# The order of the xnT eviction against the layernorm chain, and the weight split one block ahead, in a fused attention and FFN layer

## What was changed

`emit_xn_evac(i)` is emitted in iteration i itself, behind the V groups of tile i-1 and ahead of the layernorm chain of tile i+2. Before, it was emitted at the start of iteration i+1, which is behind that chain. The order on TensorE stays. In the second stage the split of block mi+1 is emitted ahead of the groups of block mi, instead of ahead of its own.

```diff
     for i in range(NT):
-        if i >= 1:
-            emit_xn_evac(i - 1)
         k.wait("te", "se", se_lnapply[i])
...
             emit_v_group(0, tc, ve_xn_evac[tc])
             emit_v_group(1, tc, ve_xn_evac[tc])
+        emit_xn_evac(i)
         if i + 2 < NT:
             emit_ln_chain(i + 2)
         if i == 1:
             emit_wsplit(0)
             emit_wsplit(1)
-    emit_xn_evac(NT - 1)
...
     xn_all = ve_xn_evac[NT - 1]
+    emit_wsplit(2)
     for mi in range(2, 8):
-        emit_wsplit(mi)
+        if mi + 1 < 8:
+            emit_wsplit(mi + 1)
         for n in range(4):
             emit_qk_group(mi, n, xn_all)
         te_wuse[mi] = k.cnt["pe"]
```

## What the kernel has to compute

```python
xn = (x - mean(x)) / sqrt(var(x) + 1e-5)           # x: (8, 2048, 1024)
q, k, v = split(einsum('bnd,ed->bne', xn, w_qkv))  # 512 features each
sim = einsum('bid,bjd->bij', q, k) * 512 ** -0.5   # causal mask
s = einsum('bnd,od->bno', softmax(sim) @ v, w_out) + b_out
g = silu(down(silu(gate(xn)) * up(xn)))            # int weights / 127, hidden 3072
return x + s * g
```

## Baseline

| | us |
|---|---|
| time, median of 2 runs | 2042.99 (2032.64 to 2053.35) |
| profiled execution, its own time | 2018.15 |
| its span, slowest core (core 1) | 2016.6 |
| TensorE matmul busy | 1672.1 (83%) |
| VectorE busy | 429.6 (21%) |
| ScalarE busy | 257.8 (13%) |
| spans of the 8 cores | 1991.2 to 2016.6 |
| mean granted TensorE clock, core 1 | 0.899 |

### Profiler output for the unedited kernel

One profiled execution on the slowest core, in us unless ns is written; L12 is line 12 of the kernel. 1 busy time (PEld: TensorE's weight loads), 2 busy tenths in 40 slices (PEclk: granted clock), 3 DMA queues, 4 the chain that ended last, 5 costly groups with the idle time before them and its releaser, 6 DMA issues.

```text
span 2016.6 us, 20532 instructions; the slowest of 8 cores (1991.2 to 2016.6 us)
## 1 busy us (share of the span) xinstructions
PE 1672.1 (83%) x7748; PEld 794.9 (39%) x7748; DVE 429.6 (21%) x740; ACT 257.8 (13%) x415; POOL 1.9 (0%) x7
## 2 busy tenths in 40 slices
PE   4657568886955288887999998999989999899996
PEld 3344343332422134443444443444434444344442
DVE  5221221111211023221222003221032210222201
ACT  2221211011111022121010010000010000100001
POOL 0000000000000000000000000000000000000000
PEclk9767778888766699998999999999989999899998
DMA  4000100001699700001333324334243342433323
GB/s 128 32 32 21 42 1 21 21 0 42 86 124 115 102 22 22 32 21 42 78 80 87 112 86 123 74 75 129 74 131 73 75 129 75 130 73 79 109 73 125
DMA packets 235969, 146.17 MB, mean 72 GB/s; under 512 B 202785, under 2 KB 211233, under 8 KB 235298
## 3 DMA queue, kind: packets, MB, share of 16 engines
q1 hardware_dynamic: 234674, 123.89, 22.7%
q0 software_dynamic: 624, 18.87, 8.4%
q10 hardware_dynamic: 576, 2.10, 0.3%
HBM read 146.94 MB, written 35.65 MB: 91 GB/s over the span
## 4 chain that ended last, share of the span: by engine, by line
PE 74%; DVE 7%; DMA 6%; ACT 4%; another core or an unknown queue 3%; issue 3%; DVEq 1%; ACTq 0%; SPq 0%
PE psA L247 49%; PE psA L932 8%; PE psB L676 5%; PE psB L932 4%; PE psB L742 4%; PE psC L932 4%; DMA sscr<-stl 2%; DMA xin<-x 2%; DMA wub<-wub_scr 1%; DVE xnT_lo L448 1%; ACT xnsc L425 1%; DMA wof_st<-woutT 1%; DVE otl L965 1%; DVE otl L962 1%
## 5 line engine op out<-in xcount | busy, mean ns | idle before, releaser
L247 PE MATMUL psA<-xnT_hi,wgb 128*128 128x512 f16 x768 | 296.8, 386 | 33.5 <-DMA wub<-wub_scr 31.2
L247 PE MATMUL psA<-xnT_lo,wgb 128*128 128x512 f16 x768 | 296.5, 386 | 0.0
L247 PE MATMUL psA<-xnT_hi,wub 128*128 128x512 f16 x768 | 291.1, 379 | 0.0
L247 PE MATMUL psA<-xnT_lo,wub 128*128 128x512 f16 x768 | 291.1, 379 | 0.0
L848 DVE SCALAR_TENSOR_TENSOR hfs<-psA,hsc 128x512 f32<-128x512 f32 x96 | 66.4, 691 | 477.6 <-PE psA L247 473.8
L247 PE MATMUL psA<-xnT_hi,wqh 128*128 128x512 f16 x256 | 108.4, 423 | 50.1 <-DVEq L998 50.1
L840 ACT ACTIVATE hsc<-psA,zeroc 128x512 f32<-128x512 f32 x96 | 66.0, 687 | 597.8 <-PE psA L247 562.2
L247 PE MATMUL psA<-wvh,xnT_hi 128*128 128x256 f16 x256 | 82.3, 322 | 70.0 <-DVEq L998 70.0
L247 PEld LDWEIGHTS psA<-xnT_hi,wgb 128*128 128x128 f16 x768 | 76.3, 99 | 130.6 <-issue 43.8
L932 PE MATMUL psA<-wdb,hT_hi 128*128 128x512 f16 x384 | 115.4, 382 | 13.1 <-DVEq L998 10.9
L932 PE MATMUL psA<-wdb,hT_lo 128*128 128x512 f16 x384 | 116.0, 384 | 0.0
(11 more groups left out here) (109 smaller groups left out, 1663.1 us busy)
## 6 DMA issues: line engine op xcount, KB each, us to landing
wgb<-wgb_scr SPq DMA_DIRECT2D x96, 256.0 KB, 3.5
wub<-wub_scr SPq DMA_DIRECT2D x96, 256.0 KB, 4.0
wdb<-wdb_scr SPq DMA_DIRECT2D x96, 256.0 KB, 2.6
xt<-x SPq DMA_DIRECT2D x16, 512.0 KB, 3.3
sscr<-stl SPq DMA_DIRECT2D x16, 512.0 KB, 2.6
sin<-sscr SPq DMA_DIRECT2D x16, 512.0 KB, 5.8
xin<-x SPq DMA_DIRECT2D x16, 512.0 KB, 6.9
out<-otl SPq DMA_DIRECT2D x16, 512.0 KB, 3.4
```

Of the source, the lines that this page charges most:

```text
L247: k.op("te", lambda e, lf=lf, rf=rf, j=j, n=n, pf=psum_ap_fn: e.matmul(pf(), lf(), rf(), start=(j == 0), stop=(j == n - 1)), inc=(inc if j ...
```

## Forecast, written ahead of the run

The prediction took waits for xnT's eviction behind a later layernorm chain, then for weight splits, to set the pace. Savings of 60 and about 33 us sum to 93 us off 2043 us: 1950 us, range 1915 to 1985 us.

## On the chip

Change in run time: -5.8%.

The changed kernel takes 1901.02 us (median of 11 runs, 1898.6 to 1934.67); the kernel before took 2033.62 us beside it (median of 10). The ratio is 0.9419, with a 95% interval from 0.936 to 0.9477: 5.8% or about 118 us less. Runs in which the cores of one die (0 to 3 or 4 to 7) were held at a lower clock for a long time are left out of this ratio but not of the medians, and so 118 us is less than the difference of the two medians.

What follows compares the result with a forecast made beforehand.

Steps and rivals of the forecast that it cites:

- 12 long breaks, each worth about 5 us: 60 us: First stage, before V matmuls: moving the layernorm chain behind xnT's eviction shortens 12 long breaks by about 5 us each, 60 us.
- five of the six breaks of the second stage, 5 x 6.6, about 33 us: Second stage, from 312 us: splitting weights a block ahead removes five of six breaks and their half-clock matmuls, about 33 us.
- Nothing behind 475 us changes its work; it starts earlier.: Everything after 475 us: the same work, only started earlier, with no gain of its own.
- a denser TensorE lowers the granted clock: Rest of the kernel: clock 0.84 instead of 0.90 adds some 115 us, about 2060 us; slower given chance 0.01.

## Afterwards

### Why the prediction was right, and by how much it fell short

The forecast was 1950 us, with 1915 to 1985 us as its range, and the difference forecast was 93 us. The measured gain is 5.8% (ratio 0.9419), about 118 us. Put on the 2043 us that the forecast started from, that is 1924 us, inside the range; the measured median itself, 1901 us beside a before of 2034 us, lies 14 us under its lower end. Direction and cause hold; the size was too small.

**Main cause: the xnT eviction stood behind the layernorm chain of a later tile in the queues of VectorE and ScalarE.** With the eviction alone moved, the kernel took 1948.5 us against 2040.2 us, 4.5% less (ratio 0.9483 to 0.962), and the second stage began at 233 to 239 us instead of 303 to 316. With only the statistics taken from in front of the eviction and all else as before, each of the 12 breaks shrank by 2.2 us and the stage by 25 to 28 us. The Trainium skill, "TensorE: Matmul & The Clock Gate", section "Architectural detail", calls the queues of ScalarE and VectorE strictly first in, first out; by that, an eviction can't overtake a chain that waits ahead of it. This trace agrees: in the period that ends at 116.42 us in the kernel before, xnT_hi began at 113.65 us, 0.15 us after the later tile's apply (the last step of the layernorm chain) had ended, though its own transposes had been done before the V matmuls at 100.66 us began.

**The step "12 long breaks, each worth about 5 us: 60 us".** Right in cause, short in size. Like with like, on core 6, the first stage gave 66.7 us. The forecast took one period of before (15.8 us) and one late one (10.6 us) and rounded their difference of 5.2 us to 5 us. Of the 5.2 us, 4.8 are the break itself, some 58 us for twelve, and so it was priced well: idle time of TensorE fell by 52.5 us from tile 2 on, and 5.5 us were won before it. What was priced too low is the rest, 0.4 us a period or 5 us: the same 960 matmuls took 8.7 us less, since TensorE was granted 0.88 in place of 0.80. Over all periods without q groups the mean on core 6 was 16.0 us before and 10.3 us after; 12 times 5.7 us is 68 us.

**The step "five of the six breaks of the second stage, 5 x 6.6, about 33 us".** Right: 32.7 us on core 6. 20.7 us of it was idle time and 12.1 us the half clock behind each break. With extra matmuls keeping TensorE at work in the breaks of the kernel before, a block took 20.89 us and not 23.4, which shows that the slow start was the clock's (0.50, 1.2 GHz) and nothing else.

**"Nothing behind 475 us changes its work; it starts earlier."** It holds: the FFN stayed within 8 us of what it was on every core (1061 to 1066 us against 1064 to 1069), and from the end of the second stage core 6 took 5.8 us more, within what its runs and cores differ by.

**The term that was missing: which core is the slowest.** The sum of 93 us is close to what core 6 gained (93.7 us from 1992.5 to 1898.8 us), partly by luck: the two stages gave 99.5 us there, and attention took 6.5 us back. The time is that of the slowest core, and in the profile before that was core 1 (2016.6 us), 24 us behind core 6 on the same program. Of these, 9.3 us were lost in the first stage to the clock: the mean granted clock there was 0.73 against 0.80, with stretches of busy TensorE at 0.81 where core 6 had 1.00. Another 11.0 us were lost in attention, where other cores with core 1's clock (0.83) lost less; their cause is open. The forecast read its rows from the slowest core but didn't compare them with the others. Core 6 was the exception there: in three other runs of the kernel before (2029.7 to 2040.2 us) the mean clocks of the cores were 0.889 to 0.905, and the two slowest cores in each were at 0.889 to 0.894.

**The way in which it could have ended slower: "a denser TensorE lowers the granted clock".** It did not in the profile of the changed kernel (mean clocks 0.934 to 0.942). In four of its other runs cores 4 and 5 were at mean clocks of 0.912 to 0.927 and ended at 1908 to 1933 us. With eight matmuls that nobody needs added in each break that is left, the first stage was 18 us shorter; then six cores were granted 0.81 in the second stage and needed 151.3 to 151.8 us for 127.2 us of work. Beside before, that kernel took 0.9437 of the time (0.9362 to 0.9512) and the changed one 0.9419 (0.936 to 0.9477): no gain, and no loss that stands clear of noise. With the split ahead alone, in the profiled run, six cores gave back 11 to 20 of the 33 us in the same way.

What stays open: why some cores fall to 0.81 and when. In the profile of the changed kernel all eight ran 576 matmuls back to back at 0.98 to 0.99; in the profile of the one with extra matmuls, six of them did not. No run here tells whether the extra work or chance of the run decided it; since cores of the changed kernel also fell behind in four runs without any extra matmuls, chance has a part. Of the 118 us, 94 are what core 6 gained by the breaks and the clock behind them; the 24 us of the slowest core are shown in one trace of each kernel, about 9 of them as the clock's and the rest without a cause.

### What to carry to other kernels

In a program with one queue for each engine, put the work that the bottleneck engine waits for ahead of the work that only a later iteration needs, and check that the moved work fits beside the bottleneck's next piece. Price a break on TensorE by its length plus the matmuls at half clock behind it: 4.1 us of break cost 6.6 us here. Before you take a sum from the slowest core, look at its granted clock beside that of the others; part of its time may belong to that run of the core and not to the program.

### What the runs showed of the hardware

There is a third level of TensorE's clock, 0.81, seen while TensorE was busy. It lasted for as much as a whole stage. It came most often in pairs of neighbouring cores: 0 and 1 in the first stage of the kernel before, 2 and 3 with the layernorm statistics moved ahead, 0 to 5 in the changed kernel with extra matmuls in its breaks. In that last one core 5 ran 382 matmuls in 100 us of unbroken work, where in the changed kernel it ran 465. It also took whole dies: in the kernel before with extra matmuls in its breaks, cores 0 to 3 were at 0.81 from 100 to 180 us and cores 4 to 7 at 1.00, and in a run of the kernel before of 2268.3 us the mean clocks of cores 0 to 3 were 0.784 to 0.811 and those of cores 4 to 7 0.89 to 0.90.

The Trainium skill, "TensorE: Matmul & The Clock Gate", Part 1, describes a peak-current limiter that takes a whole die to 13/16 of the clock once three of its cores run dense matmuls, and advises to budget for that. The level agrees (13/16 is 0.8125), and so do the whole dies just named. As a rule it does not hold here: the other die was at 1.00 in the same stretch with the same work, cores 4 and 5 of one die were at 0.81 and 6 and 7 at 0.97 in the same stretch of the changed kernel with extra matmuls, and all eight cores of the changed kernel ran the second stage at 0.98 to 0.99 and the FFN, over 1060 us of dense work, at 0.97 to 0.98. By that rule the second stage would take what it took on the cores at 0.81, some 152 us, and the FFN, an estimate from the rule, over 1200 us; 126 to 127 and 1061 to 1066 us were measured.

A break of 8.3 us in which TensorE does 24 matmuls that nobody needs cost less than one in which it stands idle, on the cores whose clock held: 13.7 us against 16.0 us a period, for the same useful work. On cores 0 to 3 of that run, at 0.81 for part of it, the first stage still ended 10 to 22 us earlier than before on the same core.
